# Two graph layers on one core: the places of all stages in a 32-slot cycle are set anew

## The chip, the cores and the metric

One core of a Trainium2 chip runs the whole program. The metric is the device time of one execution in microseconds. The engines named are TensorE (PE, with its weight loads PEld), VectorE (DVE), ScalarE (ACT), GpSimd (POOL) and SyncE (SP), which issues the DMAs.

## The reference

Eight batches of x with shape (1024, 128), and one adjacency matrix of 1024 x 1024. Each batch goes through two blocks with a residual and a layer norm:

```
L0: r1 = relu(x W1 + b1)                       # 1024 x 256
    h  = r1 Wfc;  att = softmax_j(leaky(f1_i + f2_j))         # no mask
    r1 = elu(elu(att h)) + r1
    r2 = relu(r1 W2 + b2)                      # 1024 x 128
    h2 = r2 Wh;   att = softmax_j(leaky(f1_i + f2_j) where adj)
    out = relu(elu(elu(att h2)) + r2)
x = layernorm(x + out)
L1: q, k, v = x Wq + bq, ...                   # 4 heads of 32
    att = softmax(q k^T / sqrt(32) where adj);  out = (att v) Wo + bo
x = layernorm(x + out)
```

## The kernel before

**Units and slots.** The masked attention of L1 is cut into units: 8 row tiles x 4 heads = 32 units a batch, 256 in all. A unit goes through five steps: `scores` (TensorE, L447, into pscore), `row_max` with the mask added (VectorE, L1066, and L1070 for the bias), `exponentials` (ScalarE, L775), `turn`, eight transposes (TensorE, L456, into pturn), and `keep_turned` (ScalarE, L783, into pt). After eight units `products` multiplies with the values (L470). pscore and pturn have one buffer each, so the scores of a unit wait for the row max of the last, and a turn waits for the keep of the last.

Everything is written out as a stream of slots. A cycle g has 32 slots u; slot u of cycle g is that of unit m = 32 (g - 1) + u - 26. In slot m TensorE does the scores of m + 2 and the turn of m, VectorE the row max of m + 2, ScalarE the keep of m - 1 and the exponential of m + 1. Around these each engine's `slot(g, u)` does the stages of the other work that the tables give to u: for batch g the first graph attention, for batch g - 1 the second one, layer norm, queries, keys and values. All engines run through the same slots in the same order, each at its own pace, and wait on semaphores. Within a slot the order is that of the code: on TensorE scores, stages, second and first attention products (`att2`, `att1`), then the unit's turn, then `products` where m is a multiple of 8 (u = 2, 10, 18, 26).

**Stages.** In the order of a batch: `turn_x` (XT_AT, L315), `first_mlp` (R1_AT, L322) and `keep_r1`, `first_h` (H_AT, L329) and `keep_h`, `node_top`/`find_top` (TOP1_AT), `f1_rows`/`f1_plus_top` (ROWS1_AT), `gat0_weights` (WEIGHTS_AT, 16 pieces, VectorE L932), `att1` (ATT1_THROUGH: how many of its 64 steps are done by the end of slot u; eight steps are a row tile, L354), `gat0_row` (copies on ScalarE L712, L713), elu (ELU_AT, ScalarE L692, L694, added on VectorE a slot later), `turn_z` (Z_AT), `second_mlp` (R2_AT), `second_h` (H2_AT), and at TOP2_AT the top and the f1 rows of the second attention. Then for the next cycle `over` (ScalarE L733) and `masked` (VectorE L959) per column tile (OVER_AT), `att2` (ATT2_THROUGH, L402), elu, residual, variance, `norm1`, `turn_x1`, Q_AT, K_AT, V_AT. Per half batch of L1: `accumulated` (OT_AT), `heads_out`/`divided` (ON_AT), `turn_divided` (ONT_AT), `projection` (PROJ_AT, L493), variance (LN2_AT), `norm2` on ScalarE (NORM2_AT, L800), then the store. The numbers of these last are relative to the batch's first unit: 33 is u = 27.

**Banks.** All stages of TensorE but the unit's write into a ring of three PSUM banks px; `room` takes the one filled longest ago and waits until it is evacuated. An attention row holds a bank from its first step to its last.

**First and last cycle.** Cycle 0 has no units; there VectorE also turns the adjacency into masks, one row tile (`links`, L885 to L888) behind each `gat0_row`. The last cycles have no new batch.

The DMA queue of SyncE does for each cycle, in order: store of the second half of batch g - 3, load of x (`load_x`), `stack` (16 DMAs that lay out q and k, each head ahead of its first scores), store of the first half of g - 2, `load_head`.

## Time and profile before

| | |
|---|---|
| median of 3 runs | 1288.68 us (1288.66 to 1292.83) |
| profiled execution, own time | 1296.17 us |
| its span, first to last instruction | 1294.4 us |
| TensorE busy | 1141.3 us, 88% |
| VectorE busy | 853.3 us, 66% |
| ScalarE busy | 852.3 us, 66% |
| one cycle of 32 slots | 150.2 us |

Busy time is the union of an engine's operations. Matmuls overlap in the pipeline, and after a wait the first one's whole way through counts as busy. A slot is measured here from the first matmul of its scores to that of the next slot's.

### The profile page before, as it was taken

Reading aid. Unit: us, or ns where it says so; the run is one execution under the profiler, and the core shown is the slowest. Engines: PE = TensorE matmul, PEld = TensorE weight load, DVE = VectorE, ACT = ScalarE, POOL = GpSimd, SP = SyncE. Lnnn points to the kernel's source line nnn. Section 1 sums busy time; section 2 is a strip of 40 time slices with the busy share of each in tenths; the row PEclk is TensorE's granted clock in tenths of the full one; section 3 lists DMA queues with packets and bytes.
Section 4 is the critical chain, followed back from the end, with each engine's and each line's share of the span. In section 5 each row is a group of like instructions: output and inputs, shape, how many; then the busy total and the mean of one; then the engine's idle time right before and its main releaser. Section 6 shows DMA issues by size and latency. Waiting matters only on the chain.

```text
span 1294.4 us, 21883 instructions
## 1 busy us (share of the span) xinstructions
PE 1141.3 (88%) x8330; PEld 884.1 (68%) x8330; DVE 853.3 (66%) x2160; ACT 852.3 (66%) x1329; POOL 49.0 (4%) x40
## 2 busy tenths in 40 slices
PE   6979899998899898998999988998999987888774
PEld 4758678766687677866787666876777765756452
DVE  4866467764877567765787648775778647685452
ACT  1462586666757767666867668577767668677773
POOL 0000000010001000010000100010000100010000
PEclk9999899999999999999999999999999999987896
DMA  5010300010000200002000100002000010001000
GB/s 189 1 33 1 82 1 2 1 47 28 1 26 1 73 2 2 26 5 70 1 26 1 49 26 1 25 2 73 1 1 26 14 45 1 26 11 48 10 1 17
DMA packets 37541, 32.13 MB, mean 25 GB/s; under 512 B 3648, under 2 KB 30272, under 8 KB 37440
## 3 DMA queue, kind: packets, MB, share of 16 engines
q1 hardware_dynamic: 37440, 30.75, 8.6%
q8 instruction: 67, 1.10, 0.4%
q14 instruction: 34, 0.28, 0.1%
HBM read 13.96 MB, written 4.19 MB: 14 GB/s over the span
## 4 chain that ended last, share of the span: by engine, by line
PE 70%; ACT 12%; DVE 10%; issue 6%; DMA 0%; POOL 0%; DVEq 0%; ACTq 0%; SPq 0%; POOLq 0%
PE pturn L456 15%; PE px L354 15%; PE po L470 9%; PE px L402 9%; PE pscore L447 6%; PE px L329 5%; ACT pt L783 4%; DVE sm L1066 3%; PE px L322 2%; PE px L372 2%; DVE pw L959 2%; ACT sm L775 2%; PE px L343 2%; PE px L493 1%; ACT on L800 1%
## 5 line engine op out<-in xcount | busy, mean ns | idle before, releaser
L1066 DVE CUSTOM_DVE_ANT_0 sm<-pscore,mask 128x1024 f32<-128x1024 f32 x256 | 313.3, 1224 | 277.9 <-PE pscore L447 199.3
L783 ACT ACTIVATE pt<-pturn 128x1024 f32<-128x1024 f32 x256 | 260.9, 1019 | 222.9 <-PE pturn L456 222.8
L456 PE MATMUL pturn<-ident,sm 128*128 128x128 f32 x2048 | 279.8, 282 | 55.5 <-ACT pt L783 53.0
L456 PEld LDWEIGHTS pturn<-ident,sm 128*128 128x128 f32 x2048 | 241.1, 145 | 97.6 <-issue 86.2
L775 ACT ACTIVATE sm<-sm,nb 128x1024 f32<-128x1024 f32 x256 | 292.3, 1142 | 0.0
L354 PE MATMUL px<-hx,pw 128*128 128x257 f32 x1024 | 242.8, 383 | 16.2 <-DVE rrep L1047 7.2
L354 PEld LDWEIGHTS px<-hx,pw 128*128 128x128 f32 x1024 | 190.8, 191 | 59.8 <-DVE rrep L1047 9.7
L447 PE MATMUL pscore<-kst,qst 96*128 96x512 f16 x512 | 156.6, 387 | 7.0 <-DVE mx L1066 6.6
L402 PEld LDWEIGHTS px<-h2x,pw 128*128 128x128 f32 x1024 | 125.1, 192 | 13.3 <-DVE pw L959 6.8
L402 PE MATMUL px<-h2x,pw 128*128 128x129 f32 x1024 | 128.0, 276 | 4.4 <-DVE pw L959 3.7
L470 PE MATMUL po<-pt,vs 128*32 128x256 f32 x2048 | 128.0, 406 | 1.2 <-ACT pt L783 1.2
L470 PEld LDWEIGHTS po<-pt,vs 128*32 128x32 f32 x2048 | 66.0, 117 | 54.7 <-issue 18.4
L959 DVE SCALAR_TENSOR_TENSOR pw<-pw,uv,maskT 128x1024 f32<-128x1024 f32 x64 | 80.4, 1279 | 5.1 <-ACT pw L733 5.1
L733 ACT ACTIVATE pw<-rrep,nv,uv 128x1024 f32<-128x1024 f32 x64 | 76.7, 1231 | 0.1
L329 PE MATMUL px<-wfx,r1T 128*128 128x258 f32 x256 | 62.6, 389 | 14.8 <-DVE hx L906 12.8
L712 ACT ACTIVATE att<-px,rden 128x256 f32<-128x256 f32 x64 | 30.1, 470 | 61.9 <-DVE nrden L939 61.9
L329 PEld LDWEIGHTS px<-wfx,r1T 128*128 128x128 f32 x256 | 46.8, 190 | 31.2 <-DVE hx L906 19.1
L447 PEld LDWEIGHTS pscore<-kst,qst 96*128 96x128 f16 x512 | 45.9, 99 | 28.2 <-issue 12.8
L932 DVE TENSOR_SCALAR pw<-rrep,uv 128x512 f32<-128x512 f32 x128 | 61.5, 542 | 0.0
L775 ACT ACTIVATION_READ_ACCUMULATOR sm<-sm,nb 128x1 f32 x256 | 49.7, 194 | 0.0
L1070 DVE TENSOR_SCALAR nb<-mx 128x1 f32<-128x1 f32 x256 | 39.4, 154 | 8.9
L791 ACT ACTIVATE oT<-po 128x512 f32<-128x512 f32 x16 | 9.6, 598 | 53.2 <-PE po L470 53.2
(129 smaller groups left out, 1150.3 us busy)
## 6 DMA issues: line engine op xcount, KB each, us to landing
el<-in_x SPq DMA_DIRECT2D x8, 512.0 KB, 4.1
pt<-in_adj SPq DMA_DIRECT2D x1, 4096.0 KB, 14.9
xin<-in_x SPq DMA_DIRECT2D x8, 512.0 KB, 4.4
qst<-xin SPq DMA_DIRECT2D x32, 128.0 KB, 2.7
kst<-rrep SPq DMA_DIRECT2D x32, 128.0 KB, 2.6
out_y<-on SPq DMA_DIRECT2D x16, 256.0 KB, 2.2
...
```

Source lines behind the costliest of these rows:

```text
L329: last = nc.tensor.matmul(dst[:, 0:GW], r1T[:, k, jt * P:(jt + 1) * P], wfx[:, k, :], start=(k == 0), stop=(k == FK - 1))
L354: last = nc.tensor.matmul(px[bank_of[f_att1, b, it]][:, 0:F + 1], pw[:, jt, it * P:(it + 1) * P], hx[:, jt, 2:GW + 1], start=(jt == 0), st ...
L402: last = nc.tensor.matmul(px[bank_of[f_att2, b, n]][:, t * (D + 1):(t + 1) * (D + 1)], pw[:, jt, it * P:(it + 1) * P], h2x[:, jt, 2:HW + 1 ...
L447: last = nc.tensor.matmul(pscore[:, c * BANK:(c + 1) * BANK], qst[:, h, it * P:(it + 1) * P], kst[:, h, c * BANK:(c + 1) * BANK], start=Tr ...
L456: last = nc.tensor.transpose(pturn[:, jt * P:(jt + 1) * P], sm[:, n % NS, jt * P:(jt + 1) * P], ident[:, :])
L470: last = nc.tensor.matmul(po[h * HD:(h + 1) * HD, columns], vs[:, jt, h * HD:(h + 1) * HD], pt[:, kept_in(b, 2 * p * H + h)[0], :, jt * P: ...
L733: nc.scalar.activation(pw[:, jt, :], rrep[:, :], ACT.Relu, bias=nv[:, jt:jt + 1], scale=uv[:, 1, 0, jt:jt + 1]).then_inc(s_over.sem, 1)
L775: nc.scalar.activation(sm[:, n % NS, :], sm[:, n % NS, :], ACT.Exp, bias=nb[:, n:n + 1], scale=SCALE, accum_out=den[:, n:n + 1]).then_inc( ...
L783: nc.scalar.activation(pt[:, buffer, tile_of_pair, :], pturn[:, :], ACT.Copy).then_inc(s_kept.sem, 1)
L932: nc.vector.tensor_scalar(pw[:, jt, part], rrep[:, part], uv[:, 0, 0, jt:jt + 1], uv[:, 0, 1, jt:jt + 1], ALU.mult, ALU.max).then_inc(s_p1 ...
L959: nc.vector.scalar_tensor_tensor(pw[:, jt, :], pw[:, jt, :], uv[:, 1, 1, jt:jt + 1], maskT[:, jt, :], ALU.add, ALU.mult).then_inc(s_p2.sem, 1)
L1066: nc.vector.tensor_tensor_reduce(out=sm[:, n % NS, :], in0=pscore[:, :], in1=mask[:, n // H, :], scale=1.0, scalar=-3.0e38, op0=ALU.add, o ...
```

## The change

Nearly all tables get new numbers. No stage is added or left out, and all shapes stay. What is new beside numbers: `first_h` now belongs to batch e (for H_AT below 29 the same batch as before), and `over` and `masked` to batch s, so that they may stand in slot 31 already; the last batch has its own places for all its L1 stages (*_LAST); in 12 slots (TURN_FIRST) the unit's turn stands ahead of att2 and att1, in 14 (EXP_FIRST) the exponential stands right behind the keep, and in 4 (MAX_LATE) the row max stands at the end of VectorE's slot. Ahead of the second attention's f1 rows VectorE now waits for the stack DMAs of the batch before.

```diff
     SHIFT = 26
     XT_AT = 29
-    R1_AT = {31: 0, 0: 1}
-    H_AT = {1: (0, 1), 2: (2, 3), 3: (4, 5), 4: (6, 7)}
+    R1_AT = {30: 0, 31: 1}
+    H_AT = {0: (0, 1, 2), 1: (3,), 2: (4, 5), 3: (6,), 4: (7,)}
     TOP2_AT = 30
-    FACTORS2_AT = 31
-    OVER_AT = {0: (0,), 1: (1,), 2: (2,), 3: (3, 4), 4: (5,), 5: (6, 7)}
+    FACTORS2_AT = 30
+    OVER_AT = {31: (0, 1), 1: (2,), 2: (3, 4, 5), 3: (6,), 6: (7,)}
     TOP1_AT = 5
     ROWS1_AT = 6
     FACTORS1_AT = 7
-    ATT2_THROUGH = [0, 1, 2, 3, 5, 6, 18, 30, 42, 50, 64]
-    WEIGHTS_AT = {9: range(0, 4), 10: range(4, 8), 11: range(8, 11), 12: range(11, 14), 13: range(14, 16)}
-    ATT1_THROUGH = [0] * 11 + [4, 9, 14, 19, 24, 29, 33, 37, 41, 45, 50, 55, 60, 64]
-    MIN_AT, ELU2_AT, RESIDUAL1_AT, VARIANCE_AT, NORM1_AT = 12, (13, 14), (15, 16), 17, 18
+    ATT2_THROUGH = [0, 0, 0, 2, 4, 6, 17, 32, 36, 56, 62, 64]
+    WEIGHTS_AT = {7: (0,), 8: (1, 2, 3), 9: (4,), 10: (5,), 11: (6, 7), 13: (8,), 14: (9, 10), 15: (11, 12, 13), 17: (14,), 19: (15,)}
+    ATT1_THROUGH = [0, 0, 0, 0, 0, 0, 0, 0, 0, 2, 2, 3, 6, 12, 17, 22, 29, 34, 38, 38, 46, 51, 52, 56, 64]
+    MIN_AT, ELU2_AT, RESIDUAL1_AT, VARIANCE_AT, NORM1_AT = 13, (13, 14), (14, 16), 17, 19
     X1T_AT, Q_AT, K_AT, V_AT = 19, 20, 21, 27
-    ELU_AT, Z_AT, R2_AT, H2_AT = (21, 23, 25), (23, 27), (24, 28), (25, 29)
+    ELU_AT, Z_AT, R2_AT, H2_AT = (20, 23, 25), (23, 26), (26, 28), (27, 29)
-    OT_AT, ON_AT, ONT_AT, PROJ_AT = (17, 33), (21, 34), (22, 35), (26, 36)
-    LN2_AT, NORM2_AT, LN2_LAST, NORM2_LAST = (28, 45), (30, 47), (28, 37), (30, 39)
+    OT_AT, ON_AT, ONT_AT, PROJ_AT = (18, 33), (20, 35), (23, 36), (28, 39)
+    LN2_AT, NORM2_AT = (28, 46), (32, 49)
+    OT_LAST, ON_LAST, ONT_LAST, PROJ_LAST = (18, 34), (19, 36), (21, 36), (30, 36)
+    LN2_LAST, NORM2_LAST = (30, 36), (32, 44)
+    PRODUCTS_AT = 0
+    TURN_FIRST, EXP_FIRST, MAX_LATE = (1, 3, 4, 5, 6, 7, 20, 21, 22, 26, 27, 30), (0, 4, 5, 7, 8, 9, 11, 13, 18, 19, 23, 26, 28, 30), (11, 13, 16, 19)
...
+                b, n = unit(m)
+                if b is not None and u in TURN_FIRST:
+                    turn(b, n)
                 if there(t):
                     att2(t, att2_through(u - 1), att2_through(u))
                 if there(h):
                     att1(h, att1_through(u - 1), att1_through(u))
-                b, n = unit(m)
-                if b is not None:
+                if b is not None and u not in TURN_FIRST:
                     turn(b, n)
...
                     keep_turned(b, n)
+                b, n = unit(m + 1)
+                if b is not None and u in EXP_FIRST:
+                    exponentials(b, n)
...
             def f1_plus_top(b, n, c):
+                if n == 1 and c == 0:
+                    for h in range(H):
+                        after(dve, s_stack[h], b - 1, 16 * 4)
...
                 for b, half in late(m - 1, LN2_AT, LN2_LAST):
                     norm2(b, half)
+                b, n = unit(m + AHEAD)
+                if b is not None and u in MAX_LATE:
+                    row_max(b, n)
```

## Rows read from the trace of the kernel before

**Rows 1.** Stretches: length; busy PE, PEld, DVE, ACT, POOL; granted clock, DMA share, GB/s.
```profile
0.00:77.50 77.50, 62.39 (x333) 48.61 (x334) 43.38 (x95) 27.64 (x50) 0.82 (x8) 1.00 0.29 93
163.64:1063.69 900.05, 826.49 (x6179) 649.81 (x6177) 618.60 (x1578) 627.51 (x985) 35.17 (x23) 0.99 0.08 21
1063.69:1194.54 130.85, 110.43 (x868) 81.40 (x866) 89.44 (x226) 99.15 (x146) 6.03 (x4) 0.91 0.08 21
1194.54:1294.40 99.86, 66.20 (x546) 41.52 (x543) 43.74 (x128) 62.79 (x94) 3.02 (x3) 0.85 0.03 9
```
**Rows 2.** One cycle in stretches: slots 24-29, 30-6, 7-19, 20-23.
```profile
590.59:620.54 29.95, 25.37 (x198) 18.71 (x196) 12.92 (x29) 20.61 (x39) 0.00 (x0) 0.94 0.12 35
620.54:661.26 40.72, 36.98 (x280) 28.91 (x278) 31.91 (x60) 30.60 (x42) 0.00 (x0) 1.00 0.01 1
661.26:718.02 56.76, 55.94 (x459) 46.51 (x457) 44.10 (x136) 37.88 (x61) 5.01 (x3) 1.00 0.05 15
718.02:740.76 22.74, 19.75 (x105) 14.53 (x103) 14.82 (x41) 15.81 (x24) 1.02 (x1) 1.00 0.26 63
sum 150.17, PE 138.04 PEld 108.66 DVE 103.76 ACT 104.91 POOL 6.03; mean PE 34.51 PEld 27.16 DVE 25.94 ACT 26.23 POOL 1.51
```
**Rows 3.** Slots 7, 17 and 18 of a cycle, the same columns.
```profile
661.26:665.25 3.99, 3.99 (x36) 3.83 (x34) 3.07 (x11) 3.58 (x7) 0.00 (x0) 1.00 0.00 0
704.31:707.36 3.05, 3.05 (x21) 2.62 (x19) 2.12 (x8) 2.15 (x3) 0.00 (x0) 1.00 0.00 0
707.36:714.09 6.73, 6.73 (x85) 4.53 (x82) 6.07 (x29) 3.90 (x6) 1.64 (x1) 1.00 0.01 2
```
**Rows 4.** Timeline of slots 24 to 26 (start, length, idle before); slot 26's window.
```profile
593.70 1.64 ACT L800 ACTIVATE on<-on,stat 128x128 f32<-128x128 f32 x4
...
602.24 1.94 PE L456 MATMUL pturn<-ident,sm 128*128 128x128 f32 x8 [3.23 <-ACT pt L783]
...
604.11 4.38 PE L470 MATMUL po<-pt,vs 128*32 128x256 f32 x64
...
748.59:758.61 10.02, 6.79 (x77) 3.79 (x74) 1.99 (x4) 5.79 (x10) 0.00 (x0) 0.83 0.18 54
```
**Rows 5.** Timeline: held banks in slots 21 and 6.
```profile
729.87 1.14 PE L354 MATMUL px<-hx,pw 128*128 128x257 f32 x4 [1.21 <-DVE rrep L1047]
...
656.71 1.16 PE L343 MATMUL px<-ident,hx 128*128 128x128 f32 x8 [1.36 <-DVE top L915]
```
**Rows 6.** Groups by line: busy us, mean ns, idle before, releaser.
```profile
L1066 DVE CUSTOM_DVE_ANT_0 sm<-pscore,mask 128x1024 f32<-128x1024 f32 x256 | 313.3, 1224 | 277.9 <-PE pscore L447 199.3 <-issue 77.3 <-DVE att L999 0.2
L775 ACT ACTIVATE sm<-sm,nb 128x1024 f32<-128x1024 f32 x256 | 292.3, 1142 | 0.0
...
L959 DVE SCALAR_TENSOR_TENSOR pw<-pw,uv,maskT 128x1024 f32<-128x1024 f32 x64 | 80.4, 1279 | 5.1 <-ACT pw L733 5.1
L733 ACT ACTIVATE pw<-rrep,nv,uv 128x1024 f32<-128x1024 f32 x64 | 76.7, 1231 | 0.1
```
**Rows 7.** Timeline of the last cycle, slots with nothing but the unit.
```profile
1239.53 1.06 PE L456 MATMUL pturn<-ident,sm 128*128 128x128 f32 x8 [0.82 <-ACT pt L783]
...
1240.69 1.02 ACT L783 ACTIVATE pt<-pturn 128x1024 f32<-128x1024 f32 x1 [0.18 <-PE pturn L456]
```
**Rows 8.** Timeline of cycle 0: links, weights and attention.
```profile
35.06 0.69 DVE L885 TENSOR_SCALAR sm<-pt 128x1024 bf16<-128x1024 int32 x1
...
37.39 1.00 DVE L932 TENSOR_SCALAR pw<-rrep,uv 128x512 f32<-128x512 f32 x2
...
46.81 0.17 DVE L937 RECIPROCAL rden<-px 128x1 f32<-128x1 f32 x1 [0.65 <-PE px L354]
```
**Rows 9.** Timeline of the end: half 0's norm2, last turn, last products.
```profile
1266.60 1.65 ACT L800 ACTIVATE on<-on,stat 128x128 f32<-128x128 f32 x4 [0.27 <-DVE stat L1039]
...
1270.43 1.19 PE L456 MATMUL pturn<-ident,sm 128*128 128x128 f32 x8 [2.88 <-ACT pt L783]
...
1272.79 6.24 PE L470 MATMUL po<-pt,vs 128*32 128x256 f32 x64 [1.17 <-ACT pt L783]
```

More of the change, by code:

```diff
@@ L58, in build @@
     assert D == P and FK == 2 and NC == 2 and NT == 8 and TC == HALF
-    SHIFT = 26
     AHEAD = 2
     CYCLES = B + 3
+    SHIFT = 26
     XT_AT = 29
-    R1_AT = {31: 0, 0: 1}
-    H_AT = {1: (0, 1), 2: (2, 3), 3: (4, 5), 4: (6, 7)}
+    R1_AT = {30: 0, 31: 1}
+    H_AT = {0: (0, 1, 2), 1: (3,), 2: (4, 5), 3: (6,), 4: (7,)}
     TOP2_AT = 30
-    FACTORS2_AT = 31
-    OVER_AT = {0: (0,), 1: (1,), 2: (2,), 3: (3, 4), 4: (5,), 5: (6, 7)}
+    FACTORS2_AT = 30
+    OVER_AT = {31: (0, 1), 1: (2,), 2: (3, 4, 5), 3: (6,), 6: (7,)}
     TOP1_AT = 5
@@ L523, in slot @@
                         queries_or_keys(t, 1, wks)
+                if there(e):
+                    for jt in H_AT.get(u, ()):
+                        first_h(e, jt)
                 if there(h):
-                    for jt in H_AT.get(u, ()):
-                        first_h(h, jt)
                     if u == TOP1_AT:
@@ L545, in slot @@
                         turn_links()
-                for b, half in late(m, ON_AT):
+                for b, half in late(m, ON_AT, ON_LAST):
                     heads_out(b, half)
-                for b, half in late(m, ONT_AT):
+                for b, half in late(m, ONT_AT, ONT_LAST):
                     turn_divided(b, half)
-                for b, half in late(m, PROJ_AT):
+                for b, half in late(m, PROJ_AT, PROJ_LAST):
                     projection(b, half)
+                b, n = unit(m)
+                if b is not None and u in TURN_FIRST:
+                    turn(b, n)
                 if there(t):
@@ L555, in slot @@
                     att1(h, att1_through(u - 1), att1_through(u))
-                b, n = unit(m)
-                if b is not None:
+                if b is not None and u not in TURN_FIRST:
                     turn(b, n)
                 pair = m // (2 * H) - 1
-                if m % (2 * H) == 0 and 0 <= pair < B * HALF:
+                if m % (2 * H) == PRODUCTS_AT and 0 <= pair < B * HALF:
                     products(pair // HALF, pair % HALF)
@@ L832, in slot @@
                     factors(h, 0)
+                if there(s):
+                    for jt in OVER_AT.get(u, ()):
+                        over(s, jt)
                 if there(t):
-                    for jt in OVER_AT.get(u, ()):
-                        over(t, jt)
                     if u in ELU2_AT:
@@ L843, in slot @@
                         high_half(t, 1, bks)
-                for b, half in late(m, OT_AT):
+                for b, half in late(m, OT_AT, OT_LAST):
                     accumulated(b, half)
-                for b, half in late(m, ONT_AT):
+                for b, half in late(m, ONT_AT, ONT_LAST):
                     keep_onT(b, half)
@@ L850, in slot @@
                 b, n = unit(m + 1)
-                if b is not None:
+                if b is not None and u not in EXP_FIRST:
                     exponentials(b, n)
@@ L1116, in slot @@
                 b, n = unit(m + AHEAD)
-                if b is not None:
+                if b is not None and u not in MAX_LATE:
                     row_max(b, n)
@@ L1136, in slot @@
                         gat0_weights(h, k)
-                if there(t):
+                if there(s):
                     for jt in OVER_AT.get(u, ()):
@@ L1140, in slot @@
                             dve.wait_ge(s_mtc.sem, NT)
-                        masked(t, jt)
+                        masked(s, jt)
+                if there(e):
+                    for jt in H_AT.get(u, ()):
+                        keep_h(e, jt)
                 if there(h):
-                    for jt in H_AT.get(u, ()):
-                        keep_h(h, jt)
                     if u == TOP1_AT:
@@ L1169, in slot @@
                         values(t)
-                for b, half in late(m, OT_AT):
+                for b, half in late(m, OT_AT, OT_LAST):
                     denominators(b, half)
-                for b, half in late(m, ON_AT):
+                for b, half in late(m, ON_AT, ON_LAST):
                     divided(b, half)
-                for b, half in late(m, PROJ_AT):
+                for b, half in late(m, PROJ_AT, PROJ_LAST):
                     residual2(b, half)
```

## The prediction, made before the changed kernel ran

> **What bounds the kernel now.** I read the wide stretches first [rows 1]. Nearly all the time is six repeats of one cycle of 32 slots: 900.05 us, 150.0 each. Then one cycle in four stretches [rows 2]: TensorE is busy 138.0 of 150.2 us, VectorE 103.8, ScalarE 104.9. So TensorE sets the pace, and what can be won is its idle time and what clings to it.
>
> Busy time hides part of that, so I priced TensorE's work from slots in which it never waits [rows 3]. Slot 7 is scores, 12 matmul pairs of the second attention and a turn; slot 17 is scores, 4 pairs of the first attention and a turn; slot 18 is slot 17 and the products. With scores at 0.43 (a start to the next group's) these give, in us: scores plus turn 1.31, a first-attention pair 0.43, a second-attention pair 0.223, products 3.7. The rest by the same column rate: one first_h 0.86, each half of an MLP layer, queries and keys 1.71, eight turned tiles (turn_z, turn_x, values half, projection) 0.87, f1 rows 1.75. All stages of a cycle sum to 131.2. The cycle takes 19 more: 12.1 idle, 1.6 by the clock (next paragraph), and some 0.27 per restart, for after a wait the pipeline fills again while counted as busy.
>
> Where are the 19? The slot around the worst shows it [rows 4]: ScalarE has two rows, two exponentials of elu, h2 copies (and norm2 a slot earlier) ahead of its exponential, so the turn of slot 26 stands 3.23 us; the clock granted in that slot is then 0.83, between the two levels of 1.2 and 2.4 GHz, and the turn takes 1.94 where 1.06 is its length [rows 7], the products 4.38 where they are priced 3.7: 1.6 us. The next are held banks: K's low half late on VectorE, find_top late behind two masked passes [rows 5]. By stretch, measured against priced work: slots 24-29 29.95 against 22.8, 30-6 40.7 against 35.1, 7-19 56.8 against 54.9, 20-23 22.7 against 18.5.
>
> **The change.** It adds no operation and removes none (one wait of VectorE on stack DMAs is added at slot 30; these DMAs, whose data scores need in slots 24 to 27, are landed by then: zero, hidden by those slots' 20 us). Its worth is therefore the idle time of the new order. I walked one new cycle slot by slot, giving each engine its own clock and each operation its duration: row max 1.44 with its bias, masked 1.24, weight 0.48, keep_h 0.38, row copies 0.72 on ScalarE, over 1.13, exponential 1.14, keep 1.0 [rows 6]. The first three and over and masked are the rows' means less what overlaps, the small ones their own durations plus a gap. Hand-offs: turn start to keep 1.16, keep start to next turn 1.17 [rows 7]; scores start to row max 0.77 and row max start to the scores that it frees 1.37, bound from below by its own 1.22. An operation starts at the latest of three times: its engine is done with what stands ahead, its input is there, its px bank (three in a ring) is evacuated. As a check I walked slots 3-6 of the old order: 3.3, 4.9, 2.4 and 7.3 against measured 3.3, 4.9, 2.3 and 7.4.
>
> The new slots, in us, with what they wait for:
> Slots 24-29: 4.75, 2.3, 7.95, 3.95, 3.0, 3.9 = 25.9. Slot 26 now has second_mlp and turn_z (2.6 us) ahead of its turn, keep_h2 has left slot 25 and norm2 slot 24. Counted from the walk's start (slot 28 = 0), slot 25 starts at 123.0. ScalarE: keep to 124.24, the last row to 125.0, elu's two exponentials to 126.35, the exponential to 127.5, the next keep to 128.5, so the turn may start at 128.65. TensorE: slot 25's turn waits from 123.45 to 124.4, slot 26 starts at 125.3, scores to 125.75, second_mlp to 127.45, turn_z to 128.3 (its input came at 127.15). The 3.23 us become 0.35; slot 25 waits 0.95 for its keep, slot 29 0.4 for banks. No wait near 3 us, so I take the clock at 1.00 here, which is 1.6 us less.
> Slots 30-6: 6.5, 3.0, 4.25, 3.4, 6.75, 2.6, 2.6, 2.65, 5.75 = 37.5. Slot 30 gains first_mlp, behind f1 rows whose second half still waits for find_top (from 8.9 to 9.5 in the walk: row max at 7.7 to 9.15, then the reduction); its first_mlp banks are free by 10.7, when f1_plus_top has read the first half, and it starts at 10.4 and 11.25, unhindered; slot 0 waits for r1 0.35, slot 1 0.2 for row max and 0.15 for a bank, slots 5 and 6 together 0.9. VectorE is the close second: masks 0, 1 and 3 to 5 end 3.1 and 1.1 us behind TensorE's slots 31 and 2, the products (3.7) take this up. Old slots 4 and 6, which lost 1.1 and 1.36 idle, lose little: over starts a slot earlier and find_top has no two masks in front.
> Slots 7-19: 4.65, 2.2, 6.65, 6.35, 2.2, 2.6, 3.9, 4.2, 3.45, 5.2, 3.9, 6.75, 2.2 = 54.3. VectorE has 6.0 us in slot 8 against TensorE's 2.2, but 20 second-attention pairs follow in slot 9: that slot's row max is done 0.7 before slot 10's scores want it. norm1 moves to slot 19, where turn_x1 wants it at once; with the late row max it ends about when slot 18's products do. Only slot 14 waits, 0.3.
> Slots 20-23: 7.75, 5.2, 2.65, 3.95 = 19.6. In slot 20 elu's four tiles precede Q's halves on ScalarE: keep to 99.9, elu to 102.25, first half of Q to 102.95, its low half on VectorE to 103.75; the sixth attention row, in turn at 102.65, waits 1.2 for that bank. Slot 21's K copies no longer wait for elu; the turn ahead of the attention covers them.
> Sum 137.2; ten restarts at 0.25 add 2.5: 139.7 a cycle, 10.3 less, six times: -62.
> The moved first and last parts. Filling [rows 8]: the weights of the second half now stand in slots 13 to 19, behind four rows with links on VectorE, 2.3 us each; and each of these waits for its row: links 0 to 3 end at about 37, 42, 46 and 50, the last weight stands behind the fourth, and the fifth attention row, whole at 46.8 before, is so at about 51: +4 (nothing to +6). The SP queue keeps its order; a store now goes two slots later, load_head behind it still lands before slot 29, load_x before slot 16, both by over 3 us. Draining: the end of cycle 7 and cycle 8 have no new batch, and units, masks and row copies alone set each slot; the busiest engine's load per slot sums to 110 in cycle 8 against 115 before (this stretch measured 130.9, with the four slots ahead) [rows 1], I take -4.5, bounds -8 and 0. The end [rows 9]: norm2 of half 0 stood ahead of the last exponential, which cost its turn 2.88 us idle; it moves behind the last keep, under the products of 6.2 us: -2 (it ends 2.7 after them begin, and its store has 4 us to land before the last division wants the buffer; uncovered, that would cost some 2).
> Together 1294.4 - 62 + 4 - 4.5 - 2 = 1229.9 of span, 1231.7 of that execution's own 1296.2 (1.8 lie around the span). The median of the runs, 1288.7, is 7.5 under that execution, so 1224; with a little for a wait that I missed, 1226.
>
> **Rivals.** *A held turn holds everything (the other side).* Twelve slots put the turn ahead of the attention products. If exponential or keep is late there, nothing behind it starts. The drain shows the price where a turn has no cover: 0.82 us idle in a round of 2.33 [rows 7]. At 0.82 and 0.27 for each of twelve, a cycle costs 13.1 more than my walk, 152.8, and the whole 1305. It decides from 0.86 a slot. Against it: in the walk nearly all of these turns find their keep done. The Trainium skill (TensorE: Matmul & The Clock Gate, Part 3, "What overlaps and what doesn't") states that matmuls start and end strictly in order; by that a late turn cannot be passed, and the trace agrees: the products of slot 26 start 1.87 after the turn that waited 3.23 [rows 4]. Could it be passed, this rival would cost nothing and 1226 would stand; in order, it is the 1305 above.
> *VectorE sets slots.* Its load is above TensorE's in slots 2 (with masks), 8, 14, 19, 30 and 31. If gaps between its operations, which I priced scantly, use up the 0.2 to 0.7 us by which it is early, each costs up to 1: 5 a cycle, gain 5.3, about 1257.
> *The change moves idle time without removing it.* The crudest sum, each slot by its busiest engine, gives 150.2 before and 150.6 after, and the first is the measured cycle. Then 1289 give or take 5. Against it: it allows no work to lie over into the next slot, and the old slots 6 and 26 are far above it.
> *No waits at all*: 131.2 and a few restarts, about 1190.
>
> **Numbers.** My walk 0.66 (1208 to 1240), VectorE 0.19, moved idle 0.05, held turns 0.06, better 0.04. The range 1208 to 1260 leaves out the last, the two bad ones and the slow end of VectorE. Errors in the walk: 2.5 a cycle either way is 15 us. Faster 0.89, within 0.5% (6 us, about what can be told from nothing) 0.05, slower 0.06.
>
> **What would show it.** A cycle of 138 to 142; slot 26 near 8 us with a wait under 1 and clock 1.00; slot 6 near 5.8; slot 20 longer than before, near 7.8, waiting on Q's low half; the fill later by some 4 us at the first slot 30; the last turn without a 2.9 us wait. Wrong: idle of 0.8 ahead of turns in slots 1, 3 to 7 and 20 to 22 (held turns), or scores waiting on the row max in slots 3, 9, 15 and 20 (VectorE).

## The result and the profile after

| | before | after |
|---|---|---|
| median | 1290.15 us (1288.66 to 1292.83, 4 runs) | 1192.41 us (1189.68 to 1193.94, 4 runs) |
| ratio | | 0.9232, 95% interval 0.9210 to 0.9253 |
| profiled execution, own time | 1296.17 us | 1193.59 us |
| its span | 1294.4 us | 1191.7 us |
| TensorE busy | 1141.3 us, 88% | 1102.9 us, 93% |

The change saves 98 us at the median. The forecast was 1226 with a range of 1208 to 1260: direction and place were right, the size was too small by 34 us, and the time lies outside the range.

First the wide stretches of the changed kernel, cut at the same slots as [rows 1] (length; busy PE, PEld, DVE, ACT, POOL; granted clock, DMA share, GB/s).

```profile
0.00:76.63 76.63, 61.85 (x333) 48.40 (x334) 43.37 (x95) 27.85 (x50) 0.82 (x8) 1.00 0.28 94
159.74:973.31 813.57, 801.30 (x6178) 643.61 (x6176) 618.82 (x1578) 632.35 (x985) 35.17 (x23) 1.00 0.09 23
973.31:1098.27 124.96, 102.06 (x861) 76.26 (x859) 88.57 (x225) 99.75 (x146) 6.03 (x4) 0.97 0.09 22
1098.27:1191.70 93.43, 64.14 (x554) 41.39 (x551) 44.47 (x129) 62.70 (x94) 3.02 (x3) 0.89 0.03 9
```

Against [rows 1]: the start up to slot 28 of cycle 1 gives 3.9 us, the six cycles 86.5 (135.6 each, from 150.0), the next stretch 5.9, the last 6.4; 102.7 of span. In the six cycles TensorE's idle time fell from 73.6 to 12.3 us (length less busy), which is 61.3, and its busy time fell by 25.2 although it does the same work. VectorE and ScalarE are busy for the same time to within 1%. Those 25.2 are a part of each wait's price that idle time doesn't show: the lower clock in the one slot where it was granted (slot 26, clock 0.83 before), and the way through the pipeline after each wait, which counts as busy. How they divide is worked out further down.

One cycle in the stretches of [rows 2] (slots 24-29, 30-6, 7-19, 20-23):

```profile
546.92:572.43 25.51, 24.58 (x203) 18.78 (x200) 14.89 (x38) 20.83 (x38) 0.00 (x0) 1.00 0.20 53
572.43:609.41 36.98, 36.64 (x283) 29.03 (x281) 32.01 (x62) 33.60 (x48) 0.00 (x0) 1.00 0.01 1
609.41:663.44 54.03, 54.03 (x455) 45.58 (x452) 43.96 (x134) 35.59 (x57) 3.27 (x3) 1.00 0.05 16
663.44:682.73 19.29, 18.53 (x103) 14.22 (x101) 12.93 (x35) 15.74 (x25) 2.75 (x2) 1.00 0.22 53
sum 135.81, PE 133.78 PEld 107.61 DVE 103.79 ACT 105.77 POOL 6.03; mean PE 33.45 PEld 26.90 DVE 25.95 ACT 26.44 POOL 1.51
```

TensorE is busy 133.8 of 135.8 us; slots 7 to 19 hold no idle time at all. What is left is in five slots: 20 (0.76), 25 (0.83), 30 (0.29), 26 (0.10) and 0 (0.05). Before there were fifteen such slots with 12.1 us.

Slots 25 and 26 in the timeline of TensorE (start, length, tile, idle before and what ended it), which answers to [rows 4]:

```profile
551.70 0.60 PE L451 MATMUL pscore<-kst,qst 96*128 96x512 f16 x2
553.12 1.06 PE L460 MATMUL pturn<-ident,sm 128*128 128x128 f32 x8 [0.83 <-ACT pt L790]
554.02 0.60 PE L451 MATMUL pscore<-kst,qst 96*128 96x512 f16 x2
554.46 1.88 PE L376 MATMUL px<-r1T,w2s 128*128 128x512 f32 x4
556.18 1.04 PE L368 MATMUL px<-ident,att 128*128 128x128 f32 x8
557.31 1.06 PE L460 MATMUL pturn<-ident,sm 128*128 128x128 f32 x8
558.30 3.66 PE L474 MATMUL po<-pt,vs 128*32 128x256 f32 x64
```

The turn of slot 26 has second_mlp (L376) and turn_z (L368) ahead of it and waits no more, the products take 3.66 where they took 4.38, and the slot is 7.87 us long where it was 10.02.

Slot 20 has the longest wait but one. It is a wait for the bank of the sixth attention row:

```profile
528.81 1.05 ACT L699 ACTIVATE el<-el 128x1024 f32<-128x1024 f32 x1
...
529.89 1.15 ACT L701 ACTIVATE el<-el,minus 128x1024 f32<-128x1024 f32 x1
...
530.95 1.25 ACT L773 ACTIVATE xin<-px,bqs 128x512 f16<-128x512 f32 x2
531.65 1.41 DVE L1061 SCALAR_TENSOR_TENSOR xin<-px,bqs,xin 128x512 f16<-128x512 f32 x2 [1.82 <-ACT xin L773]
...
532.46 2.87 PE L358 MATMUL px<-hx,pw 128*128 128x257 f32 x12 [0.77 <-DVE xin L1061]
```

elu's two exponentials (L699, L701) stand on ScalarE ahead of Q's copy (L773), VectorE's low half (L1061) follows the copy, and TensorE stands until the low half is out of the bank: the chain that the prediction walked.

The end, which answers to [rows 9]:

```profile
1171.24 1.06 PE L460 MATMUL pturn<-ident,sm 128*128 128x128 f32 x8 [1.26 <-ACT pt L790]
...
1173.33 1.63 ACT L807 ACTIVATE on<-on,stat 128x128 f32<-128x128 f32 x4
...
1173.48 3.66 PE L474 MATMUL po<-pt,vs 128*32 128x256 f32 x64 [1.17 <-ACT pt L790]
```

norm2 of half 0 (L807) stands behind the last keep and lies under the products. The last turn waits 1.26 us instead of 2.88. The products after it take 3.66 us at a granted clock of 1.00 instead of 6.24 at 0.58; that difference is not the new order's alone, as the experiments show.

And VectorE in cycle 0, which answers to [rows 8] (L951 reads an attention row's sums, L946 is a weight, L896 the first operation of a row of links):

```profile
30.55 1.45 DVE L946 TENSOR_SCALAR pw<-rrep,uv 128x512 f32<-128x512 f32 x3
32.33 0.17 DVE L951 RECIPROCAL rden<-px 128x1 f32<-128x1 f32 x1 [0.34 <-PE px L358]
32.60 0.68 DVE L896 TENSOR_SCALAR sm<-pt 128x1024 bf16<-128x1024 int32 x1
...
45.45 0.54 DVE L946 TENSOR_SCALAR pw<-rrep,uv 128x512 f32<-128x512 f32 x1
46.78 0.17 DVE L951 RECIPROCAL rden<-px 128x1 f32<-128x1 f32 x1 [0.79 <-PE px L358]
```

The first row is read 2.5 us earlier than the 34.8 of before, since five fewer weights stand ahead of it on VectorE (nine instead of fourteen, 0.46 us each). The last weight is done at 46.0, and TensorE goes on with the fifth row 0.30 us late for it:

```profile
46.04 2.22 PE L358 MATMUL px<-hx,pw 128*128 128x257 f32 x9 [0.30 <-DVE pw L946]
```

That row is read at 46.78, where before it was read at 46.81.

### The profile page after: what moved, and what is told of

Same layout as the page of the kernel before. It is cut to its first block and busy times, and to the rows that moved or that the text cites. A ratio compares the mean times of both kernels' runs of the same rounds, so it can differ in the third digit from the quotient of the medians.

```text
span 1191.7 us, 21897 instructions
## 1 busy us (share of the span) xinstructions
PE 1102.9 (93%) x8330; PEld 869.8 (73%) x8330; DVE 853.1 (72%) x2160; ACT 857.8 (72%) x1329; POOL 49.0 (4%) x40
## 5 line engine op out<-in xcount | busy, mean ns | idle before, releaser
L460 PE MATMUL pturn<-ident,sm 128*128 128x128 f32 x2048 | 271.2, 276 | 32.8 <-ACT pt L790 31.7
L460 PEld LDWEIGHTS pturn<-ident,sm 128*128 128x128 f32 x2048 | 235.8, 142 | 82.6 <-issue 70.5
L358 PE MATMUL px<-hx,pw 128*128 128x257 f32 x1024 | 239.9, 381 | 6.6 <-DVE xin L1061 4.9
L358 PEld LDWEIGHTS px<-hx,pw 128*128 128x128 f32 x1024 | 188.4, 190 | 38.8 <-DVE xin L1061 7.8
L406 PEld LDWEIGHTS px<-h2x,pw 128*128 128x128 f32 x1024 | 122.6, 192 | 9.4 <-DVE hx L917 2.9
L474 PE MATMUL po<-pt,vs 128*32 128x256 f32 x2048 | 118.7, 384 | 1.2 <-ACT pt L790 1.2
L973 DVE SCALAR_TENSOR_TENSOR pw<-pw,uv,maskT 128x1024 f32<-128x1024 f32 x64 | 79.8, 1278 | 1.5 <-ACT pw L740 1.0
L946 DVE TENSOR_SCALAR pw<-rrep,uv 128x512 f32<-128x512 f32 x128 | 63.8, 539 | 9.5 <-PE px L406 9.5
L333 PEld LDWEIGHTS px<-wfx,r1T 128*128 128x128 f32 x256 | 47.3, 190 | 15.6 <-issue 2.6
L657 POOL TENSOR_TENSOR stat<-stat,half 128x4 f32<-128x4 f32 x16 | 16.2, 1011 | 656.5 <-DVE stat L1030 656.5
```

What stands on the lines that cost most here:

```text
L333: last = nc.tensor.matmul(dst[:, 0:GW], r1T[:, k, jt * P:(jt + 1) * P], wfx[:, k, :], start=(k == 0), stop=(k == FK - 1))
L358: last = nc.tensor.matmul(px[bank_of[f_att1, b, it]][:, 0:F + 1], pw[:, jt, it * P:(it + 1) * P], hx[:, jt, 2:GW + 1], start=(jt == 0), st ...
L406: last = nc.tensor.matmul(px[bank_of[f_att2, b, n]][:, t * (D + 1):(t + 1) * (D + 1)], pw[:, jt, it * P:(it + 1) * P], h2x[:, jt, 2:HW + 1 ...
L460: last = nc.tensor.transpose(pturn[:, jt * P:(jt + 1) * P], sm[:, n % NS, jt * P:(jt + 1) * P], ident[:, :])
L474: last = nc.tensor.matmul(po[h * HD:(h + 1) * HD, columns], vs[:, jt, h * HD:(h + 1) * HD], pt[:, kept_in(b, 2 * p * H + h)[0], :, jt * P: ...
L946: nc.vector.tensor_scalar(pw[:, jt, part], rrep[:, part], uv[:, 0, 0, jt:jt + 1], uv[:, 0, 1, jt:jt + 1], ALU.mult, ALU.max).then_inc(s_p1 ...
```

## The experiments

Twelve kernels ran. The medians of the kernel before beside them were 1290.2 to 1295.3 us, so ratios say more than times. "Idle" is TensorE's. The profiled executions give, in us (the stretches are those of [rows 1]; "start" reaches to slot 28 of cycle 1, "next" from slot 28 of cycle 7 to slot 0 of cycle 9):

```
                    ratio [95%]              start   six cycles (each)  next    rest
before              1                        163.64  900.05 (150.0)     130.85   99.84
after               0.9232 [0.9210, 0.9253]  159.74  813.57 (135.6)     124.96   93.43
1 tables only       0.9895 [0.9880, 0.9909]  159.76  892.42 (148.7)     137.93   89.61
2 order only        0.9956 [0.9939, 0.9972]  164.03  900.62 (150.1)     127.44   96.58
3 no turn first     0.9349 [0.9335, 0.9363]  159.78  831.97 (138.7)     127.64   89.30
4 slots 24-29       0.9696 [0.9681, 0.9711]  161.78  869.10 (144.9)     126.59   97.90
5 after again       0.9225 [0.9207, 0.9244]  159.73  813.61 (135.6)     124.94   88.64
6 fill weights      0.9213 [0.9195, 0.9230]  158.60  813.60 (135.6)     124.56   88.64
7 end only          0.9978 [0.9967, 0.9989]  162.87  899.83 (150.0)     130.85   93.65
8 better            0.9169 [0.9153, 0.9185]  159.84  805.95 (134.3)     127.42   88.63
9 no max late       0.9641 [0.9621, 0.9662]  159.76  862.77 (143.8)     132.62   89.64
10 no exp first     0.9325 [0.9304, 0.9347]  159.94  823.17 (137.2)     127.99   89.15
11 turn 23, 24      0.9194 [0.9177, 0.9211]  159.99  810.36 (135.1)     125.07   90.29
12 better, fill     0.9166 [0.9148, 0.9183]  158.10  805.93 (134.3)     124.97   90.27
```

### 1 and 2: the places without the order, and the order without the places

The first is the changed kernel with the three sets empty:

```diff
-    TURN_FIRST, EXP_FIRST, MAX_LATE = (1, 3, 4, 5, 6, 7, 20, 21, 22, 26, 27, 30), (0, 4, 5, 7, 8, 9, 11, 13, 18, 19, 23, 26, 28, 30), (11, 13, 16, 19)
+    TURN_FIRST, EXP_FIRST, MAX_LATE = (), (), ()
```

> The changed kernel with the three sets TURN_FIRST, EXP_FIRST and MAX_LATE empty: new places, old order inside each slot. Theory A (the places and the order need each other): without the late row max, slot 19's norm1 stands behind a row max that waits for TensorE's scores of slot 19, while TensorE waits for norm1 in turn_x1: some 4.7 us of idle in slot 19, and 1 to 2 in slots 20 to 22 where the turn comes after the held bank; a cycle of 141 to 144 and about 1235 to 1255 us. Theory B (the places do it all, the other engines have a quarter of their time free and absorb any order): a cycle of 136 to 137, under 1205 us.

The second is the changed kernel's code with all places set back to those of before and the three sets kept:

```diff
-    R1_AT = {30: 0, 31: 1}
+    R1_AT = {31: 0, 0: 1}
...
-    ELU_AT, Z_AT, R2_AT, H2_AT = (20, 23, 25), (23, 26), (26, 28), (27, 29)
+    ELU_AT, Z_AT, R2_AT, H2_AT = (21, 23, 25), (23, 27), (24, 28), (25, 29)
```

> The kernel before with its old places, and only the three sets of the change (turn first in 12 slots, exponential first in 14, row max late in 4). Theory A (order is fitted to the new places): within 1% of before, 1275 to 1300 us, slot 26 still with over 2 us of idle, since nothing stands ahead of its turn. Theory B (order is worth much by itself): under 1265 us. The held-turn rival of the prediction, which would hold here if anywhere since the places are not made for it: over 1305 us.

Measured: the places alone give 1.05%, the order alone 0.44%, both 7.7%. Neither is worth much by itself. For the first kernel this is theory A's mechanism, but well outside its range: a cycle of 148.7 us where 141 to 144 was expected, and 1281.7 us where 1235 to 1255 was. The places alone save 1.3 us a cycle. The windows of slots 18 and 19, and of slot 19 after its long wait, show where the rest went:

```profile
698.33:705.06 6.73, 6.73 (x84) 4.52 (x81) 2.72 (x14) 3.90 (x6) 1.64 (x1) 1.00 0.01 2
705.06:714.06 9.00, 3.94 (x23) 3.42 (x20) 4.56 (x16) 2.06 (x3) 1.42 (x1) 0.82 0.00 0
710.73:714.06 3.33, 3.33 (x17) 3.27 (x18) 0.00 (x0) 2.06 (x3) 1.42 (x1) 0.52 0.00 0
```

Slot 19 is 9.00 us long where the changed kernel has 2.19. Its timeline:

```profile
705.06 0.60 PE L451 MATMUL pscore<-kst,qst 96*128 96x512 f16 x2
705.85 1.22 DVE L1080 CUSTOM_DVE_ANT_0 sm<-pscore,mask 128x1024 f32<-128x1024 f32 x1 [4.59 <-PE pscore L451]
...
708.44 2.14 DVE L1046 TENSOR_SCALAR x<-att,stat 128x128 f32<-128x128 f32 x8
...
710.73 1.83 PE L425 MATMUL px<-ident,x 128*128 128x128 f32 x8 [5.06 <-DVE x L1046]
...
712.35 1.91 PE L460 MATMUL pturn<-ident,sm 128*128 128x128 f32 x8
```

VectorE stands 4.59 us for the scores of this slot, with norm1 (L1046) behind the row max in its queue; TensorE's turn_x1 (L425) wants norm1 in the same slot and stands 5.06 us. The Trainium skill (PSUM — Partial Sum Buffer, "Engine vs sequencer instructions") states that VectorE's queue is strictly first in, first out; the trace agrees: nothing passes the row max in those 4.59 us. Up to the end of the wait the granted clock is 1.00; in the 3.33 us after it the clock is 0.52, close to the lower level of 1.2 GHz (0.82 is the mean of the whole slot). turn_x1 and the turn take 1.83 and 1.91 us there, where each takes 1.04 in the changed kernel. So the row max placed last in slot 19 is no refinement of the new places but what makes norm1's place there possible. Five more slots wait that didn't in the changed kernel: 6 (1.18), 14 (1.08), 16 (0.75), 21 (0.61) and 29 (0.63), and 20 waits twice as long (1.58).

The second kernel shows the reverse. Slot 21 is cured by its early turn (5.20 from 6.67 us), slot 26 keeps its wait (3.23, length 10.04), and slot 6 grows from 7.40 to 9.74 us. Its timeline (the answering row is the second of [rows 5]):

```profile
654.61 2.36 ACT L739 ACTIVATE pw<-rrep,nv,uv 128x1024 f32<-128x1024 f32 x2
...
655.87 2.48 DVE L972 SCALAR_TENSOR_TENSOR pw<-pw,uv,maskT 128x1024 f32<-128x1024 f32 x2 [0.94 <-ACT pw L739]
...
658.61 2.08 PE L346 MATMUL px<-ident,hx 128*128 128x128 f32 x8 [2.12 <-DVE top L925]
...
660.47 1.74 PE L459 MATMUL pturn<-ident,sm 128*128 128x128 f32 x8
```

In slot 5 the early exponential now stands ahead of ScalarE's over (L739). VectorE stands 0.94 us for over, where before it stood 0.25, and find_top (L925) behind the two masks (L972) starts 3.28 us into the slot instead of 2.51. TensorE waits 2.12 instead of 1.36, and after it the f1 rows and the turn take 2.08 and 1.74 us instead of 1.16 and 1.04, at a mean granted clock of 0.73 from the end of the wait to the end of the slot. So with the old places the new order gains in some slots and loses in others. This kernel has the new wait of VectorE on the stack DMAs too, and its slot 30 is as before (5.21 us, 0.29 idle): that wait costs nothing, as was forecast. The wait in slot 6 is one on find_top and not on a keep: the held turn that delays everything, the rival of 1305 us, is not what shows here.

### 3, 9 and 10: one set emptied at a time

```diff
# 3
-    TURN_FIRST = (1, 3, 4, 5, 6, 7, 20, 21, 22, 26, 27, 30)
+    TURN_FIRST = ()
# 9
-    MAX_LATE = (11, 13, 16, 19)
+    MAX_LATE = ()
# 10
-    EXP_FIRST = (0, 4, 5, 7, 8, 9, 11, 13, 18, 19, 23, 26, 28, 30)
+    EXP_FIRST = ()
```

> The changed kernel with TURN_FIRST empty, the other two sets kept. Theory A: a turn at the slot's end gives the keep a round less of cover in the slots that have attention products and then a light slot (20 to 22, 26, 30, 3 to 6); some 2 to 4 us a cycle, 1207 to 1220 us. Rival (the early turn matters nowhere, since the keep is a slot away either way): within 0.5% of the changed kernel, 1187 to 1198 us.

> The changed kernel with MAX_LATE alone empty: in slots 11, 13, 16 and 19 the row max stands again ahead of weights, residual and norm1. Theory A (e1 showed 5.06 us of idle in slot 19, 1.08 in 14 and 0.75 in 16, and all three are the row max's place): a cycle of 144 to 146 us, 1238 to 1255 us for the whole. Rival (those waits need the missing early turns or exponentials too): a cycle under 140, under 1215 us.

> The changed kernel with EXP_FIRST alone empty: in 14 slots the exponential stands again behind elu, row copies, over and norm2 on ScalarE. Theory A (an early exponential matters only where ScalarE has much behind it and a turn is near: slots 26, 28 and 30, 7): 1 to 3 us a cycle, 1197 to 1212 us. Rival (no effect, ScalarE is idle a quarter of its time): within 0.3% of the changed kernel.

Measured, as the loss against the changed kernel's 0.9232: no early turn 1.2 points (3.1 us a cycle), no late row max 4.1 points (8.2 a cycle), no early exponential 0.9 points (1.6 a cycle). They sum to 6.2, and all three left out cost 6.6 (0.9895). The sums are near each other in part by luck: slot 20 loses 0.87 us without early turns, 0.79 without early exponentials and 0.92 without all three, so its loss counts once and not twice, while slot 14 loses 0.23 without the late row max and 1.3 without all three. The late row max carries two thirds: slot 19 is 9.10 us there (idle 5.06) and slot 16 6.23 (idle 0.74). Without early exponentials only slots 20 (8.32, idle 1.46) and 29 (4.36, idle 0.63) lose; slots 26, 28, 30 and 7 keep their lengths, against what was expected.

Without early turns it is slots 6 and 20 (here their windows) and 21:

```profile
612.81:619.80 6.99, 5.81 (x50) 5.47 (x48) 4.27 (x9) 3.36 (x5) 0.00 (x0) 1.00 0.01 2
673.97:682.37 8.40, 6.76 (x32) 4.81 (x30) 4.17 (x9) 5.43 (x8) 1.74 (x1) 1.00 0.00 1
```

and the line behind slot 6's wait:

```profile
616.59 1.61 PE L406 MATMUL px<-h2x,pw 128*128 128x129 f32 x12 [1.18 <-DVE pw L973]
```

Slot 6 is 1.21 us longer than in the changed kernel (5.78), of which 1.18 is idle: TensorE waits for VectorE's last mask (L973), and an early turn fills the time in which that mask is made. Twelve slots are in TURN_FIRST, but slots 1, 26, 27 and 30 have no attention products in the new tables, so their turn stands where it stood. Of the eight in which it moves, slots 6, 20 and 21 lose without it; in the other five it moves nothing that TensorE waits for.

### 4: slots 24 to 29 alone, in the kernel before

```diff
-    ELU_AT, Z_AT, R2_AT, H2_AT = (21, 23, 25), (23, 27), (24, 28), (25, 29)
+    ELU_AT, Z_AT, R2_AT, H2_AT = (21, 23, 25), (23, 26), (26, 28), (27, 29)
-    OT_AT, ON_AT, ONT_AT, PROJ_AT = (17, 33), (21, 34), (22, 35), (26, 36)
-    LN2_AT, NORM2_AT, LN2_LAST, NORM2_LAST = (28, 45), (30, 47), (28, 37), (30, 39)
+    OT_AT, ON_AT, ONT_AT, PROJ_AT = (17, 33), (21, 35), (22, 36), (26, 37)
+    LN2_AT, NORM2_AT, LN2_LAST, NORM2_LAST = (28, 45), (32, 47), (28, 37), (30, 39)
```

> The kernel before with one stretch alone re-laid: turn_z of the second half to slot 26, second_mlp to 26 and 28, second_h to 27 and 29, norm2 of the first half from slot 24 to 26, and the division, the transposes and the projection of the second half a slot later (29, 30, 31). Theory A: cover ahead of slot 26's turn is worth what it was in the whole change, 3.2 us of idle and 1.6 by the clock less some new waits: 3.5 to 5.5 a cycle of 150.2, 1257 to 1268 us. Rival (the wait moves to the next slots): under 1.5 us a cycle, over 1279 us.

Windows of its slots 25 and 26:

```profile
726.55:728.88 2.33, 1.50 (x12) 1.02 (x10) 1.39 (x3) 2.13 (x6) 0.00 (x0) 1.00 0.00 0
728.88:736.76 7.88, 7.78 (x89) 4.62 (x86) 3.18 (x6) 7.36 (x14) 0.00 (x0) 1.00 0.17 46
```

Slot 26 is that of the changed kernel to a hundredth (7.87, clock 1.00), and the whole gives 3.0% (39 us), of which the six cycles are 31. Seven new numbers, all for work of slots 24 to 31 and with no new order, are worth 40% of the change. The step that the prediction leaned on most is shown, mechanism and size.

### 5, 6 and 7: the first and last parts

5 is the changed kernel again, beside the next three on the same chip. 6 puts the second half of the weights of cycle 0 into one slot:

```diff
-                    for k in WEIGHTS_AT.get(u, ()):
+                    for k in (WEIGHTS_FILL if h == 0 else WEIGHTS_AT).get(u, ()):
+    WEIGHTS_FILL = {7: (0,), 8: (1, 2, 3), 9: (4,), 10: (5,), 11: (6, 7), 13: range(8, 16)}
```

7 is the kernel before with the last batch's places of the change:

```diff
-    LN2_AT, NORM2_AT, LN2_LAST, NORM2_LAST = (28, 45), (30, 47), (28, 37), (30, 39)
+    LN2_AT, NORM2_AT, LN2_LAST, NORM2_LAST = (28, 45), (30, 47), (30, 36), (32, 44)
+    OT_LAST, ON_LAST, ONT_LAST, PROJ_LAST = (18, 34), (19, 36), (21, 36), (30, 36)
```

> The changed kernel once more, as the measure for the three runs beside it: 0.923 of before, 1190 to 1197 us.

> The changed kernel, but in cycle 0 alone the eight weights of the second half stand in slot 13, ahead of the first attention row and its links, as nearly all of them did before. Theory A (the prediction's: links gate the last weights, late weights cost up to 4 us): the first slot 30 comes 2 to 5 us earlier, 1187 to 1191 us. Theory B (what the two traces suggest: the row copies were held up by the weights ahead of them, row 0 was read at 34.8 before and at 32.3 after): the row copies and links start 2.4 us later, the first slot 30 comes 1 to 3 us later, 1193 to 1197 us.

> The kernel before with the places of the last batch's stages alone taken from the change (OT, ON, ONT, PROJ, LN2, NORM2 of the last batch). Theory A: the end gives what it gave in the change, 5 us from slot 22 of the last cycle on (1.6 of the turn's wait and 2.6 because the last products then run at the full clock): 0.995 to 0.997 of before. Theory B (the prediction's 2 us: the wait alone, the clock of the last products is set by the idle units before them and stays low): 0.998 to 0.999.

The repeat agrees with the first measurement (0.9225 and 0.9232), and its six cycles with those of the first profile to 0.04 us. Its last stretch does not: 88.64 against 93.43 us. The windows of slots 10 and 18 of the last cycle, which carry products, first the changed kernel's first profile:

```profile
1125.04:1132.84 7.80, 7.39 (x75) 3.87 (x74) 1.99 (x7) 5.84 (x10) 0.00 (x0) 0.67 0.01 2
1149.23:1156.86 7.63, 6.80 (x77) 3.77 (x74) 1.39 (x3) 4.38 (x7) 0.00 (x0) 0.78 0.00 0
```

and the repeat's:

```profile
1124.76:1130.26 5.50, 5.20 (x75) 2.95 (x75) 2.24 (x9) 5.32 (x10) 0.00 (x0) 1.00 0.01 3
1146.64:1152.66 6.02, 5.19 (x77) 2.94 (x74) 1.39 (x3) 4.38 (x7) 0.00 (x0) 1.00 0.01 3
```

The program is the same, and 3.9 of the 4.8 us lie in these two slots, at a granted clock of 0.67 and 0.78 in one and 1.00 in the other; their idle time differs by about 0.1 in one of them and by nothing in the other. So the last stretch of one profile holds chance of about 5 us, and a difference there has to be read from the timed rounds.

Read so, the end alone (7) is worth 0.22%, 2.8 us (interval 1.4 to 4.3): its timeline has the same new end as the changed kernel,

```profile
1266.82 1.06 PE L457 MATMUL pturn<-ident,sm 128*128 128x128 f32 x8 [1.26 <-ACT pt L784]
...
1268.90 1.63 ACT L801 ACTIVATE on<-on,stat 128x128 f32<-128x128 f32 x4
...
1269.06 3.66 PE L471 MATMUL po<-pt,vs 128*32 128x256 f32 x64 [1.17 <-ACT pt L784]
```

That gain is between the two theories of experiment 7 (0.995 to 0.997, and 0.998 to 0.999), and the clock of the last products, on which they differ, goes either way. All eleven profiled executions with the new end have the last turn waiting 1.26 or 1.27 us. In seven of them the products take 3.66 us at a clock of 1.00; in those of experiments 1, 9, 11 and 12 they take 5.2 to 5.35. Here is experiment 11:

```profile
1166.43:1171.68 5.25, 5.25 (x64) 2.38 (x64) 0.10 (x1) 1.48 (x4) 0.00 (x0) 0.69 0.17 50
```

With the old end they took 6.24 in the kernel before, 5.44 in experiment 2 and 5.65 in experiment 4. So the new order's own share is the 1.6 us of the turn's wait; the full clock behind it is more frequent with it, not certain.

The other weights of cycle 0 (6) bring slot 24 of cycle 1 from 145.86 to 144.73 us, 1.1 earlier. The eight profiles of kernels with the changed places there lie between 145.86 and 146.12, and experiment 12, which has 6's places, is at 144.23, so this is more than chance. About half of it shows at the fifth row: TensorE takes 3.47 us from that row's first step to the next row's in 6, as before the change, and 4.04 in the changed kernel. In the whole time 5 and 6 can't be told apart (0.9213 and 0.9225). The place of those weights does cost something, with the sign that the prediction gave it, but about a quarter of its 4 us; theory B of experiment 6, a later start, is refuted, and theory A's 2 to 5 us is too much.

### 8, 11 and 12: a version that beats both

8 moves ScalarE's elu of slot 20 behind Q's copy and lets the turn go first in slots 23 and 24; 11 has the second edit alone; 12 is 8 with the weights of 6.

```diff
-    TURN_FIRST = (1, 3, 4, 5, 6, 7, 20, 21, 22, 26, 27, 30)
+    TURN_FIRST = (1, 3, 4, 5, 6, 7, 20, 21, 22, 23, 24, 26, 27, 30)
-                        if u == ELU_AT[n]:
+                        if u == ELU_AT[n] and u != Q_AT:
...
+                if there(h) and u == Q_AT:
+                    elu_parts(h, 0)
```

> The changed kernel with two edits at the waits that are left: in slot 20 ScalarE copies Q's halves ahead of elu's exponentials of the first four tiles, and slots 23 and 24 have their turn first too. By the same walk, slot 20 loses its wait for Q's bank (0.76 idle and 0.3 of restart) and slot 25 its wait for the keep (0.83 and 0.2): 2.0 us a cycle of 135.8, 13 us over six and a half cycles, 1178 to 1184 us, 0.989 of the changed kernel. Rival (the waits move on: elu later delays keep and exponential of slot 21, or the turn of slot 24 waits for its keep): under 0.8 a cycle, over 1187 us.

> The changed kernel with slots 23 and 24 added to TURN_FIRST, one half of e8. In e8 slot 25 fell from 2.33 to 2.06 and slot 26 from 7.87 to 7.59. Theory A (these two gains come from the early turns alone): a cycle of 135.3, 1187 to 1190 us, 0.997 to 0.998 of the changed kernel. Rival (they need slot 20's copies too): the cycle stays 135.8.

> e8 with e6's places of the second half's weights in cycle 0. The two touch different stretches, so the gains should add: e8's 1.3 a cycle and e6's 1.1 us in the filling, 1180 to 1184 us, about 0.9162 of before.

Windows of slots 20, 25 and 26 of 8:

```profile
659.74:666.24 6.50, 6.50 (x33) 4.81 (x31) 4.45 (x9) 5.86 (x9) 1.73 (x1) 1.00 0.00 1
683.07:685.14 2.07, 1.48 (x12) 1.04 (x10) 1.58 (x5) 1.44 (x3) 0.00 (x0) 1.00 0.00 0
685.14:692.73 7.59, 7.59 (x87) 4.65 (x87) 3.36 (x7) 7.03 (x14) 0.00 (x0) 1.00 0.08 22
```

8 runs in 1183.7 us, 0.9169 (0.9153 to 0.9185) of before, and 0.6% below the changed kernel beside it (0.9225, 0.9207 to 0.9244). Slot 20 gives 1.03 of its 7.53 us, of which 0.76 was idle, and slot 21 takes 0.30 back. The early turns give 0.28 in slot 26 and 0.27 in slot 25, which then stands at 2.07, the length of the last cycle's barest slots: scores to row max 0.77 and row max to the next scores 1.30. No slot is shorter than 2.06 us in any of the profiles, so this looks like the unit's own bound. The cycle falls 1.3 us where 2.0 was expected: slot 25 kept 0.59 us of idle time, and slot 21 took some back. 11 has the 0.5 of slots 25 and 26 and keeps slot 20 at 7.53: in the cycle the two edits are apart and add (135.1 and 134.3 from 135.6). By the whole time 11's interval (0.9177 to 0.9211) overlaps that of the changed kernel, so its gain rests on the cycle. 12 can't be told from 8 (0.9166 and 0.9169), as 6 can't from the changed kernel.

## Why the prediction was right in kind and wrong in size

**What bounds the kernel: right.** TensorE sets the pace and the gain is its idle time and what clings to it. Of the 86.5 us of the six cycles 61.3 are idle time and 25.2 busy time; the busy part is the clock (1.6 a cycle in slot 26, 9.6 in six) and what is left, 15.6, for ten waits fewer a cycle: an estimate of 0.26 of pipeline for each, by difference. The priced work was a little low: the cycle of experiment 8, 134.3 us less 0.96 idle and four such restarts, has some 132.4 of work, where 131.2 was priced.

**The walk: right, and better than its own account of it.** Slot lengths, walked and measured in the changed kernel:

```
slot      24    25    26    27    28    29    30    31     0     1     2     3     4     5     6
walked  4.75   2.3  7.95  3.95   3.0   3.9   6.5   3.0  4.25   3.4  6.75   2.6   2.6  2.65  5.75
found   4.78  2.33  7.87  3.99  3.02  3.51  6.47  3.03  4.21  3.15  6.74  2.64  2.63  2.33  5.78
slot       7     8     9    10    11    12    13    14    15    16    17    18    19
walked  4.65   2.2  6.65  6.35   2.2   2.6   3.9   4.2  3.45   5.2   3.9  6.75   2.2
found   4.66  2.20  6.64  6.33  2.20  2.61  3.91  3.92  3.48  5.24  3.93  6.73  2.19
slot      20    21    22    23
walked  7.75   5.2  2.65  3.95
found   7.53  5.20  2.63  3.92
```

27 of 32 slots are within 0.1 us. The sum of the walk is 137.2, the cycle 135.6 to 135.8. In slots 29, 5, 14, 1 and 20 the walk is too long by 0.2 to 0.4 each, 1.5 together: in the first four it had a wait of some 0.3 to 0.4 us that didn't come; in slot 20 it had 1.2 where 0.76 was idle and 0.27 restart, the 1.03 that experiment 8 won there.

**"Ten restarts at 0.25 add 2.5: 139.7 a cycle": this is the step that failed.** A restart is real. Slot 25 of experiment 4 is idle 0.83 and busy 1.50 where its work is 1.31 (scores plus turn), 0.19 more; slots 14 and 16 of experiment 1 are busy 4.18 and 5.49 where the same slots of the changed kernel, without a wait, are 3.92 and 5.24, 0.25 more. The Trainium skill (TensorE: Matmul & The Clock Gate, "Single matmul latency") gives a lone bf16 matmul a constant of 398 cycles at 2.4 GHz above its columns, which is 0.17 us; the matmuls here are fp32, and the trace gives 0.19 to 0.26, somewhat more. But the walk had it in already. Its hand-offs were the measured distances from the start of a turn to the start of the keep (1.16) and from scores to row max (0.77), and these hold the whole way through the pipeline; a wait in the walk ended when the released work could start, and what followed was reckoned from there. A wait in the walk is therefore idle time and restart together. Slot 25 of the changed kernel shows it: the walk had a wait of 0.95 and a slot of 2.3; the trace has 0.83 idle and 0.19 more busy, 1.02 in all, and a slot of 2.33. The surcharge counted the restart a second time, and for ten waits, where the kernel has five. The prediction's own check had said so: slots 3 to 6 of the old order, three of them with waits, came out right (17.9 walked, 17.9 measured) with no surcharge. That is 2.5 of the 4.1 us a cycle, 15 us in six; the small waits that didn't come are the other 1.4 to 1.6, about 9.

**Filling +4: wrong in sign.** The prediction put the links of the first four rows at 37, 42, 46 and 50 us and the last weight behind them. They ended at 35.0, 38.5, 42.5 and 45.5. The 4.5 us at the fourth have two parts. Two are the start: the prediction took the first row's time from the kernel before, 34.8, where fourteen weights stood ahead of it on VectorE; with nine ahead it is read at 32.33. The other 2.5 are the distance from row to row, 3.5 us on average where the prediction had 4.3. So the last weight ended at 46.0 and the fifth row kept its time (46.78). What the prediction had at nothing is the rest of the filling: in the slots behind that row the new places won 2.8 us by slot 24 of cycle 1 and 3.9 by slot 28. Experiment 6 puts 1.1 us on the place of the weights, in the direction that was argued.

**Draining -4.5: measured -5.9**, inside the bounds of -8 to 0. Part is the granted clock, 0.91 before and 0.97 after.

**The end -2: right mechanism.** The profile shows 6.4, but [rows 9] had the last products at 6.24 us with a granted clock of 0.58, which the new order doesn't settle, and the last stretch differs by 4.8 between two profiles of one program. The wait itself fell by 1.6. The timed comparison of the end alone gives 2.8 (1.4 to 4.3), with which -2 agrees.

**The way from the profile to the median: partly wrong.** 7.5 us were taken off since the profiled execution of before stood that far above its median; that of the changed kernel stood 1.2 above. This hid 6 us of the miss, and the 2 that were added for a missed wait enlarged it again: 38.2 us of span are missing, 33.6 of median. That part is luck.

**The sum:** forecast and measured, in us of span: six cycles -62 and -86.5, filling +4 and -3.9, draining -4.5 and -5.9, end -2 and -6.4; together -64.5 and -102.7. Of the 38.2 between them 24.5 are the cycles (15 the surcharge, some 9 the waits that didn't come), 7.9 the filling, 1.4 the draining and 4.4 the end, where chance has a part.

**The rivals.** *Held turns*: not found, and priced for twelve slots where only eight have attention products behind the turn. Of the early turns none but slot 20's belongs to a slot that waits more than 0.3 us, and there the wait lies at the attention behind the turn; in slots 23 and 24 two more early turns even gained. *VectorE sets slots*: not found; in slots 2, 8, 14, 19, 30 and 31 the slot is its TensorE work, with 0.29 idle in slot 30 at most. Experiment 9 shows, though, how near it is: without the late row max it does, for 8.2 us a cycle. *Moved idle time*: not found, 61 of 74 us vanished. *No waits at all*, 131.2 a cycle and some 1190 in all: the time landed here, but not by this mechanism, for the cycle is 135.6 with five waits; in part the start and the end made up for it.

**The range.** It gave 2.5 us a cycle either way for errors of the walk; the error that mattered was in one direction and could have been known: a term that the check had done without. A centre at the raw walk, 137.2, would have given 1211 with the other terms as they stood.
